# Three neighbour sums and the last attention stage: four staged programs become one straight-line program with rows kept in SBUF

### What does this kernel compute?

```python
def gine_conv(x, edge_index, w1, b1, w2, b2):      # layer 2, applied twice
    msg = jax.nn.relu(x[src]); agg = segment_sum(msg, dst)
    h = jax.nn.relu((x + agg) @ w1 + b1)
    return h @ w2 + b2
out = relu(gine_conv(x, ...)); out = gine_conv(out, ...); L2 = relu(out + out)
x = layernorm(x + L2)
# layer 3
xw = x @ W1;  agg = segment_sum(xw[src] * (dinv[src] * dinv[dst]), dst);  y = relu(agg + b1)
xw = y @ W2
e = leaky_relu((xw @ a_src)[src] + (xw @ a_dst)[dst], 0.2)
alpha = softmax of e over the edges of each dst
L3 = relu(segment_sum(alpha * xw[src], dst) + b2)
x = layernorm(x + L3)
```

### What was edited?

The four stages become one class `Tail` run in a single block: 75 sum tiles (`t`) and 25 attention tiles written out without loops. Rows are written straight to SBUF: `r[1]` takes the result of g0, `r[0]` that of g1, `r[1]` again the values of the attention. Counts and mask rows go through three buffers in one sequence. The first row and its counts are loaded in five pieces. The source terms come from a product with the attention vector broadcast over 128 columns, `src_bc`, and are written to `a_bc` by ScalarE. `x3` alone is still stored and read back.

```diff
-        aggregate(nc, "g0_", D + 1, ct, r2, post_gin(...o1=o1, deg=deg), False))
-        aggregate(nc, "g1_", D, ct, o1, post_gin(..., x3=x3, xs=xs, dinv=dinv), True))
-        aggregate(nc, "g2_", D, ct, xs, post_gcn(..., v3=v3, ad3=ad3, as3=as3))
-        gat_attention(nc, "a3_", ident, 1, 1, full, v3,
-                  post_a3(dict(ident=ident, b2=i["L3_b2"], x3=x3, out=out)), al_src_dram=as3, al_dst_dram=ad3)
+        sums_and_last_attention(nc, ident, dict(...), x2, r2, ct, full, x3, out)
...
+    def sync(self, sp):
+        def load_row(t):
+            if t >= SUMS + 3:
+                sp.wait_ge(self.s_mask, t - SUMS - 2)
+            elif t >= 3:
+                sp.wait_ge(self.s_agg, t - 2)
+            rows = self.full if t >= SUMS else self.ct_dram
+            sp.dma_start(self.ct[t % 3][:, :], row(rows, t % NT)).then_inc(self.s_ct[t % 3], 16)
...
+        for i in range(NT // PIECE):
+            a = i * PIECE
+            sp.dma_start(self.ct[0][:, a * P:(a + PIECE) * P], self.ct_dram[0, :, a * P:(a + PIECE) * P]).then_inc(self.s_first[i], 16)
+            sp.dma_start(self.r[0][:, a:a + PIECE, :], self.r2[:, a:a + PIECE, :]).then_inc(self.s_first[i], 16)
+        load_x(0)
+        gin_weights(0)
+        load_row(1)
+        load_row(2)
...
+    def tensor(self, pe):
+        for t in range(SUMS):
+            k, j = divmod(t, NT)
...
+            for a in range(NT):
+                if t == 0 and a % PIECE == 0:
+                    pe.wait_ge(self.s_first[a // PIECE], 32)
+                if k > 0 and j == 0 and a in (0, NT - 2, NT - 1):
+                    pe.wait_ge(*self.posted(k - 1, NT - 3 if a == 0 else a))
+                m = self.nc.tensor.matmul(self.acc[t % 2][:, 0:width], self.ct[t % 3][:, a * P:(a + 1) * P], rows[:, a, 0:width], start=a == 0, stop=a == NT - 1)
...
+                if t > 0:
+                    self.pe_post(pe, a, *divmod(t - 1, NT))
+        for s in range(NT):
+            self.pe_post(pe, s, 2, NT - 1)
+        for j in range(NT + 1):
+            for u in range(len(TURNS)):
+                if j < NT:
+                    self.turn(pe, j, u)
+                if u < 1:
+                    if j > 0:
+                        self.weigh(pe, j - 1, len(TURNS) - 1)
+                elif j < NT:
+                    self.weigh(pe, j, u - 1)
...
+                for c in range(2):
+                    self.nc.tensor.matmul(self.pp[:, P:2 * P], self.src_bc[:, c, :], self.hT[:, c, :], start=c == 0, stop=c == 1)
...
+                act.wait_ge(PE_.sem, PE_.at(j, "proj"))
+                A(self.a_bc[:, 0, blk], self.pp[:, P:2 * P], ACT.Copy)
+                A(self.a_bc[:, 1, blk], self.pp[:, P:2 * P], ACT.Copy, scale=0.2)
+                A(self.ad[:, j:j + 1], self.pp[:, 0:1], ACT.Copy, scale=0.8).then_inc(AC.sem, 1)
+                A(self.r[1][:, j, :], self.pp[:, D:2 * D], ACT.Copy).then_inc(AC.sem, 1)
...
+            (self.dve_gin1, self.dve_gin2, self.dve_gcn)[k](dve, t, j)
+            if t == SUMS - 2:
+                self.lift(dve, 0, 0)
+                self.masked(dve, 0, 0)
+        self.lift(dve, 0, 1)
+        self.masked(dve, 0, 1)
+        for j in range(NT + 2):
+            if 2 <= j:
+                self.dve_out(dve, j - 2)
+            if j + 1 < NT:
+                self.lift(dve, j + 1, 0)
+            if 1 <= j <= NT:
+                self.invert(dve, j - 1)
+            if j + 1 < NT:
+                self.masked(dve, j + 1, 0)
+            if 2 <= j:
+                self.dve_scale(dve, j - 2)
```

More of the change, by code:

```diff
@@ L613 @@
 TURNS = [8, 8, 8, 1]
-HALVES = [0, 13 * P, NPAD]
-NH = len(HALVES) - 1
 HALF_K = NPAD // 2
@@ L1087 @@
 MASK_AT = {0: [0, 1], 1: [2, 3], 2: [4, 5], 3: [6, 7]}
[L1090 to L1251, removed]
-                def turn_back(t, gp, h):
-                    pe.wait_ge(s_flip, t * heads + h + 1)
-                    nc.tensor.matmul(p_o[bank(gp, h)][:, P:P + HD], sumT[:, h, :], twice[:, :], start=True, stop=True).then_inc(s_back, 1)
-                def share(p, t, gp, h, u, more):
-                    n = t * heads + h
-                    if halved:
-                        if not early(n, 1):
-                            weigh(t if h else t - 1, gp if h else 1 - gp, 1 - h, u)
-                        if u == 2 and not early(n, 2):
-                            turn_back(t - 1, 1 - gp, h)
-                    elif u < 1:
-                        if not early(t, 1):
-                            weigh(t - 1, 1 - gp, 0, ntu - 1)
-                    elif more:
-                        weigh(t, gp, 0, u - 1)
-                def body(p, j, par, half, first, last):
-                    t, gp, gh = tile_of(p, j, par, half)
-                    if first:
-                        pe.wait_ge(s_v, 16)
-                    for s in range(slots):
-                        if first and p > 0 and s == ntu:
-                            pe.wait_ge(s_v2, 16)
-                        turn(p, t, gp, s // ntu, s % ntu)
-                        share(p, t, gp, s // ntu, s % ntu, True)
-                        if p == final:
-                            for step in lagged(j, par, half):
-                                P_.pe(pe, s, *step)
-                P_.pe_init(pe)
-                if halved:
-                    pe.wait_ge(s_twice, 2)
-                passes_loop(pe, body)
-                t, gp, gh = tile_of(final, NT, 1, NT // 2)
-                for k, at in enumerate(TAIL):
-                    for s in range(slots):
-                        if k == 0 and s < ntu:
-                            share(final, t, gp, 0, s, False)
-                        if k == 0 and halved and s == ntu:
-                            turn_back(t - 1, 1 - gp, 1)
-                        for step in lagged(*at):
-                            P_.pe(pe, s, *step)
-            @block.scalar
-            def _(act):
-                def weight(p, t, gp, h, e):
-                    n = t * heads + h
-                    if e == 0:
-                        act.wait_ge(s_mask, n + 1)
-                    c = slice(EXPS[e], EXPS[e + 1])
-                    nc.scalar.activation(sm[gp][h][:, c], sm[gp][h][:, c], ACT.Exp, bias=negm[:, gp, h:h + 1],
-                                         accum_out=parts[:, gp, h, e:e + 1]).then_inc(s_prob, 1)
-                def copy(t, gp, h, u):
-                    act.wait_ge(s_t, (t * heads + h) * ntu + u + 1)
-                    nc.scalar.activation(sm[gp][h][:, a_row[u] * P:a_row[u + 1] * P], p_t[u % 2][:, 0:TURNS[u] * P], ACT.Copy).then_inc(s_copy, 1)
-                def flip(t, gp, h):
-                    n = t * heads + h
-                    act.wait_ge(s_pv, (n + 1) * ntu)
-                    if not early(n, 2):
-                        act.wait_ge(s_back, n - 1)
-                    nc.scalar.activation(sumT[:, h, :], p_o[bank(gp, h)][:, 0:P], ACT.Copy).then_inc(s_flip, 1)
-                def normalise(t, gp, h, p, jj, tp):
-                    n = t * heads + h
-                    act.wait_ge(s_rden, t + 1)
-                    if halved:
-                        act.wait_ge(s_back, n + 1)
-                    else:
-                        act.wait_ge(s_pv, (n + 1) * ntu)
-                    if p < final:
-                        to = o_first[:, bass.ds(jj, 1), h * hd:(h + 1) * hd].rearrange("p j n -> p (j n)")
-                    else:
-                        to = o_t[tp][:, final * width + h * hd:final * width + (h + 1) * hd]
-                    sums = p_o[bank(gp, h)][:, (P if halved else 0):][:, 0:hd]
-                    nc.scalar.activation(to, sums, ACT.Copy, scale=rden[:, gp, h:h + 1]).then_inc(s_norm, 1)
-                def finish(p, t, gp, j, par, first, h):
-                    if first and p > 0:
-                        normalise(t - 1, 1 - gp, h, p - 1, NT - 1, 0)
-                    elif not first:
-                        normalise(t - 1, 1 - gp, h, p, j - 1, 1 - par)
-                act.wait_ge(s_tiny, 1)
-                P_.act_init(act)
-                def body(p, j, par, half, first, last):
-                    t, gp, gh = tile_of(p, j, par, half)
-                    for h in range(heads):
-                        weight(p, t, gp, h, 0)
-                        weight(p, t, gp, h, 1)
-                        copy(t, gp, h, 0)
-                        if halved and not early(t, 1):
-                            flip(t - 1, 1 - gp, h)
-                        weight(p, t, gp, h, 2)
-                        for u in (1, 2, 3):
-                            copy(t, gp, h, u)
-                        finish(p, t, gp, j, par, first, h)
-                        if p == final:
-                            for step in lagged(j, par, half):
-                                P_.act(act, h, *step)
-                passes_loop(act, body)
-                t, gp, gh = tile_of(final, NT, 1, NT // 2)
-                for k, at in enumerate(TAIL):
-                    for h in range(heads):
-                        if k == 0:
```

(233 more changed lines are left out.)

622 lines of the change are left out of this document (344 added, 278 removed).

### What does the profiler show before the change?

One profiled execution on the slowest core, in us unless ns is written; L12 is line 12 of the kernel. 1 busy time (PEld: TensorE's weight loads), 2 busy tenths in 40 slices (PEclk: granted clock), 3 DMA queues, 4 the chain that ended last, 5 costly groups with the idle time before them and its releaser, 6 DMA issues. The chain is left out here.

```text
span 4142.3 us, 73260 instructions
## 1 busy us (share of the span) xinstructions
PE 3793.5 (92%) x27513; PEld 2888.8 (70%) x27514; DVE 2339.4 (56%) x4742; ACT 2059.1 (50%) x3697; POOL 515.4 (12%) x596
## 2 busy tenths in 40 slices
PE   4999969999999999499998889699979999996999
PEld 2655636666666666377777777588858877885888
DVE  7999935556556555399999998500012220003666
ACT  1555536666666666399988887400001000002554
POOL 0000000111111111100004554300000000000222
PEclk9999979999999999799999999899989999998999
DMA  1555562333333332433343332255544435554342
GB/s 55 228 217 208 231 223 81 105 101 97 99 100 103 100 94 72 170 112 112 112 164 101 106 106 85 80 170 147 147 143 156 153 114 183 147 147 167 131 145 100
DMA packets 210822, 550.13 MB, mean 133 GB/s; under 512 B 70802, under 2 KB 174228, under 8 KB 176916
## 3 DMA queue, kind: packets, MB, share of 16 engines
q1 hardware_dynamic: 209796, 540.23, 39.0%
q10 hardware_dynamic: 784, 6.55, 0.5%
HBM read 374.52 MB, written 172.19 MB: 132 GB/s over the span
## 5 line engine op out<-in xcount | busy, mean ns | idle before, releaser
L2004 PE MATMUL g_acc<-g_r,g_ct 128*128 128x256 f32 (+1 forms) x3750 | 863.1, 383 | 61.4 <-DMA g_r<-d_r 19.4
L932 ACT ACTIVATE a_sm<-a_p_t 128x1024 f32<-128x1024 f32 (+1 forms) x800 | 670.0, 838 | 337.5 <-PE a_p_t L875 328.6
L2004 PEld LDWEIGHTS g_acc<-g_r,g_ct 128*128 128x128 f32 x3750 | 704.6, 192 | 161.4 <-issue 68.9
L889 PE MATMUL a_p_o<-a_sm,a_v 128*64 128x128 f32 x10000 | 746.7, 281 | 70.3 <-ACT a_sumT L939 70.3
L889 PEld LDWEIGHTS a_p_o<-a_sm,a_v 128*64 128x64 f32 x10000 | 553.7, 137 | 361.2 <-issue 201.9
L875 PE MATMUL a_p_t<-ident,a_sm 128*128 128x128 f32 x5000 | 715.4, 281 | 48.5 <-ACT a_sm L926 33.5
L926 ACT ACTIVATE a_sm<-a_sm,a_negm 128x1024 f32<-128x1024 f32 (+1 forms) x600 | 707.1, 1178 | 73.1 <-DVE a_negm L992 72.9
L1012 DVE CUSTOM_DVE_ANT_0 a_sm<-a_p_s,a_full 128x400 f32<-128x400 f32 x800 | 428.0, 572 | 465.9 <-PE a_p_s L861 458.2
L875 PEld LDWEIGHTS a_p_t<-ident,a_sm 128*128 128x128 f32 x5000 | 564.2, 143 | 154.9 <-issue 134.3
L861 PE MATMUL a_p_s<-a_kt,a_q 64*128 64x400 f32 x1600 | 389.6, 559 | 33.7 <-DMA a_full<-d_logs 21.3
L1028 DVE SCALAR_TENSOR_TENSOR a_sm<-a_a_bc,a_al 128x3200 f32<-128x3200 f32 x100 | 354.3, 3543 | 54.1 <-PE a_p_o L889 29.4
(11 more groups left out here) (241 smaller groups left out, 3906.1 us busy)
## 6 DMA issues: line engine op xcount, KB each, us to landing
a_mask<-d_full SPq DMA_DIRECT2D x75, 1600.0 KB, 7.0
g_ct<-d_ct SPq DMA_DIRECT2D x75, 1600.0 KB, 8.2
d_logs<-logs SPq DMA_DIRECT2D x25, 1664.0 KB, 7.0
a_full<-d_logs SPq DMA_DIRECT2D x25, 1664.0 KB
d_ct<-ct SPq DMA_DIRECT2D x25, 1600.0 KB, 5.3
d_full<-a_full SPq DMA_DIRECT2D x25, 1600.0 KB, 5.8
a_a_bc<-d_as SPq DMA_DIRECT2D x10, 1600.0 KB, 10.2
a_q<-d_q SPq DMA_DIRECT2D x100, 64.0 KB
```

What stands on the lines that cost most here:

```text
L889: m = nc.tensor.matmul(p_o[r:r + HD, 0:P], v[:, a, (p * heads + h) * HD:(p * heads + h + 1) * HD], sm[buf][:, a * P:(a + 1) * P], start=a ...
L932: nc.scalar.activation(sm[buf][:, a_row[u] * P:a_row[u + 1] * P], p_t[u % 2][:, 0:turns[u] * P], ACT.Copy).then_inc(s_copy, 1)
L2004: t = nc.tensor.matmul(acc[par][:, 0:width], ct[par][:, a * P:(a + 1) * P], r[:, a, :], start=a == 0, stop=a == NT - 1)
```

### How long did it take before?

| what | value |
|---|---|
| median time | 4152.33 us |
| profiled execution, its own time | 4144.07 us |
| its span | 4142.3 us, mean granted clock 0.966 |
| TensorE busy in the whole span | 3793.5 us (92%) |
| first product of g0 / g1 / g2, first transpose of a3 | 2691.6 / 3036.6 / 3427.7 / 3791.3 us |
| TensorE, one tile of g0 / g1 / g2 / a3 in the steady state | 12.85 / 14.0 / 12.94 / 13.6 us |

### Did it help?

Run time went down by 2.4%.

The kernel after takes 4050.03 us (median of 4 runs, 4045.61 to 4055.09), beside 4150.42 us for the kernel before on the same occasions: a ratio of 0.9762, 95% interval 0.9747 to 0.9777. The profiled span goes from 4142.3 to 4047.0 us, the mean granted clock from 0.966 to 0.976.

The account below looks back on a forecast made before the run. From g0 to the end TensorE was taken to bound the kernel, with only the seams going. 33.7 + 22.8 + 32.4 + 3 = 92 us, so 4060 us, range 4046 to 4074 us.

Parts of the forecast that it names:

- First seam: g0 to g1: idle 18.1 us, then 10.8 us for late counts, 1.8 us of waits, some 3 us low clock; 33.7 us gained.
- Second seam: g1 to g2: 12.3 us idle, 5.1 us of waits behind the last tile, rest low clock; products 22.8 us earlier.
- Third seam: g2 to a3: 35.0 us idle before; first transposes about 31 us earlier, first tile loses 1.4 us less to clock; 32.4 us.
- The chain: g2 to a3: last dense layer, four ScalarE copies, two short VectorE operations, exp of 1.14 us; some 4 us TensorE idle.
- Start: At g0's start, loads still pass 4.8 MB before the second row; the pieces give perhaps 3 us of the 19.4.
- Tile periods: Tiles of g0, g1, g2, a3: 12.85, 14.0, 12.94 and 13.6 us should hold; the source-term product keeps its streamed width.
- The other side: Instruction streams of 100 written-out tiles stall on fetch, over 1 us a tile; about 4165 us; given little, slower 0.03.

### Why was the prediction right?

The main cause of the 100 us is shown: TensorE is busy all along the last four stages (the three neighbour sums g0, g1 and g2 and the attention a3), and what the change takes away is the standstill between them. From the last product of the stage ahead to the end, the kernel takes 1470.1 us before and 1373.1 us after, and 89.8 of these 97.0 us lie in the three seams (48.6, 38.4 and 37.9 us become 12.8, 15.0 and 7.3 us). The forecast was 4060 us, the measured time is 4050.03 us. The terms that it summed came to 90.0 us against 92 us, with misses of +2.2, +0.6, -2.8 and -1.9 us; that they nearly cancel is luck. Point by point:

- *First seam, g0 to g1, 33.7 us forecast:* 35.9 us. All of TensorE's idle time there, 30.8 us, is gone, as forecast; the rest, 5.1 us, is mainly products at a low clock (mean granted clock 0.70 in this seam before, 1.00 after), where the forecast had some 3 us. In the kernel after, letting the last tile's dense layers run alone again (the drain) costs 3.1 us; a barrier with the first counts loaded behind it 11.3 us more; sending the rows through DRAM, in one block, 10.3 us more. That is 24.7 us; about 11 us are left, the size of the 10.8 us that the forecast put to a second row of counts queued late. With that one load moved up in the kernel before, its wait fell from 10.8 to 4.7 us and the seam lost 5.5 us. The row still took 6.8 us from its issue to the first product on it, so the reading of the cause holds; moving the load alone does not win all of it.
- *Second seam, g1 to g2, 22.8 us forecast:* 23.4 us. Here the drain alone is 9.3 us, as the last tile goes through a normalisation. The parts (9.3, 10.5 and 8.3 us) sum to 28.1 us, more than the seam. In the kernel before, the loads of rows and of counts were issued together (3419.08 and 3419.47 us) and overlapped, so their prices do not add.
- *Third seam, g2 to the attention, 31 us earlier plus 1.4 us less lost to the clock:* 29.6 in place of 32.4 us. The first transposes come 30.5 us earlier, but the attention grows by 1.0 us. Its first tile takes 14.63 us in place of 14.97 us, so only 0.3 of the 1.4 us came: behind the 4.4 us in which TensorE stands, the clock is at 0.50 here too. The later tiles take 13.67 us in place of 13.61 us, 1.3 us in all; with the loops of the kernel before written out, they took 13.67 us as well. The chain has one more member than the forecast named, a table load of 1.28 us on ScalarE ahead of the first exp, hidden before behind the load of the values; that the idle time came out at 4.4 us, near the forecast's 4 us, owes something to luck.
- *What held the third seam before:* the source terms are the largest part that was tried: with them alone sent through DRAM and back, the seam was 21.1 us longer. But they are not what ended it in the kernel before. There the load of the values was issued only when the mask row had landed, at 3781.02 us, and landed 10.2 us later, while the first exp was done at 3787.2 us.

```profile
3766.76 14.16 DMA a_mask<-d_full
...
3781.02 10.23 DMA a_v<-d_v
```

- *Start, 3 us forecast:* 1.1 us, the step that failed most in proportion, and no more than the scatter: this piece took 33.7 to 34.4 us in the five kernels that start as the kernel after, 33.9 to 34.7 us in the three that start as the kernel before. The first product starts 4.2 us sooner, but the second row of counts is queued no earlier (2695.19 us, against 2693.43 us with the stages ahead 1.7 us shorter), and TensorE stands 3.3 us for it. The first tile was not what bounded the start.
- *Tile periods forecast to hold:* that of g0 does (12.84 us), the others do not quite. In g1 the forecast took 14.0 us from the first tiles, ahead of the loop; inside the loop the tiles took 14.35 and 14.22 us in turn, and the average was 14.25 us. It is 14.07 us after, 4.2 us less in all, and 14.01 us with the loops of the kernel before written out. A tile of g2 goes from 12.92 to 12.77 us, 3.5 us in all. The forecast had counted only the streamed width of the product that gives the source terms; it now has 128 stationary columns in place of one, and with the one-column product put back into the kernel after a tile took 13.05 us. That is more than before, as the order of the dense products differs too, so how the 3.5 us divide is not shown. These 7.7 us make the saving in the tail, 97.0 us, larger than the 92 us forecast.
- *The other side, instruction streams that stall:* not seen in the kernel after, where TensorE is busy for at least 279.9 us of 280 us in each of the three sums and for all of 310 us in the attention, away from the seams. Written out alone, the kernel before had a tail 10.0 us longer, 9.0 of it in g0. These were waits for rows of counts, which took 10.6 us to land in the median in place of 8.7 us, and not the stall that was feared. The instruction queue moved 0.20 MB in that stage there, and 0.20 MB in the kernel after too, where nothing waits. Why those rows land later stays open; that the kernel after has a third buffer for rows may have helped, and was not tried alone.

Here is the third seam of the kernel after, on all engines, the one that still costs: dense layer, copies, two short operations on VectorE, table load, exp, transposes. The last line is a window on it, with the clock in the third number from the right.

```profile
3689.43 1.11 PE L1704 MATMUL t_pp<-t_w,t_hT 128*128 128x256 f32 x4
3690.58 0.28 ACT L1787 ACTIVATE t_a_bc<-t_pp 128x128 f32<-128x128 f32 x1 [2.11 <-PE t_pp L1704]
...
3691.12 0.48 DVE L1913 SCALAR_TENSOR_TENSOR t_sm<-t_a_bc,t_ad 128x256 f32<-128x256 f32 x1 [3.57 <-ACT t_ad L1789]
3691.64 0.42 DVE L1924 CUSTOM_DVE_ANT_0 t_sm<-t_sm,t_ct 128x256 f32<-128x256 f32 x1
...
3692.34 1.28 ACT L1817 ACT_TABLE_LOAD   x1 [0.98 <-DVE t_negm L1930]
3693.64 1.15 ACT L1817 ACTIVATE t_sm<-t_sm,t_negm 128x1024 f32<-128x1024 f32 x1
```

```profile
3695.00:3696.00 1.00, 1.00 (x5) 1.00 (x6) 0.86 (x2) 1.00 (x2) 0.00 (x0) 0.50 0.99 422
```

The trace has 1.28 us for the table load and exp 0.02 us behind it. By the Trainium skill, page "ScalarE: Activation LUTs", section "What ACT_TABLE_LOAD costs", the load takes about 1283 ns and a drain about as long comes on top for a switch; the first number agrees. Of the drain this seam shows nothing: the load starts 0.1 us behind the operation on VectorE that it waited for, and exp right behind the load, so on this path the switch cost the 1.28 us alone, and the measurement decides.

### What carries over to other kernels?

Where one engine is busy within every stage, read the seams one by one and price each part by its own chain: the last tile's dense layers run alone (the drain), the first load, the hand-on of the data. Here a barrier with the first load behind it cost 11 us, the rows through DRAM 8 to 10 us and a broadcast through DRAM 21 us. The drain cost 3 us at the first seam, but 9 us where a normalisation lies in it. The parts do not simply add, since loads overlap. Take the tile period as an average over the loop, not from the tiles written out ahead of it, and ask of an earlier start which load bounds the second tile.

### What did the runs show of the hardware?

- The barrier itself was cheap: with four blocks and no store waited for, loads were issued 1.7 us behind the last product. In the kernel before, the first load of a stage follows the last store by 8.1 us (3019.70 to 3027.81) and 7.5 us where a store of 4 bytes per partition is among the last, and by 2.8 us at the seam between g1 and g2, where there is none. In the first of these, SyncE's wait is put down to that small store, 6.7 us of it. No run isolates this. The Trainium skill, page "DMA: Bandwidth & Descriptors", section "Specifications", has transfers below 512 B as read-modify-writes; whether that is the reason no run here shows.
- The granted clock fell fast: in the kernel before the last product of g0 ended at 3018.5 us and the clock was at its lower level, 1.2 GHz, from 3021 us. Products ran again from 3036.6 us, and it was back at 2.4 GHz from 3041 us. The windows, with the clock in the third number from the right:

```profile
3019.00:3020.00 1.00, 0.00 (x0) 0.00 (x0) 0.29 (x1) 0.00 (x0) 0.00 (x0) 1.00 0.00 0
3020.00:3021.00 1.00, 0.00 (x0) 0.00 (x0) 0.00 (x0) 0.00 (x0) 0.00 (x0) 0.62 0.47 132
3021.00:3022.00 1.00, 0.00 (x0) 0.00 (x0) 0.00 (x0) 0.00 (x0) 0.00 (x0) 0.50 0.00 0
...
3039.00:3040.00 1.00, 1.00 (x4) 0.82 (x3) 0.00 (x0) 0.00 (x0) 0.00 (x0) 0.50 1.01 420
3040.00:3041.00 1.00, 1.00 (x4) 0.80 (x4) 0.00 (x0) 0.00 (x0) 0.00 (x0) 0.64 1.02 420
3041.00:3042.00 1.00, 1.00 (x7) 0.87 (x6) 0.00 (x0) 0.00 (x0) 0.00 (x0) 1.00 0.97 376
```

- Asserts on loaded trip counts are not free: with bounds checked on two multi-value loads a tile in the counting stage, the first exp of layer 0 behind it starts at 603.1 to 604.0 us in the six kernels of the experiments, in place of 564.3 us in the kernel before and 562.8 us in the kernel after, some 40 us later.
